# Language-model tower with routed FFN: scattered record without the unrouted sum, accumulating output scatter, the sum made in place later in the step

**Profile.** The page is one execution under the profiler, slowest core; times in us unless marked ns, Lnnn a source line. Parts: engine busy times, 40 slices in busy tenths (PEclk is TensorE's granted clock), DMA queues, the critical chain, the costliest instruction groups (busy, mean ns, idle before and its releaser), DMA issues.

```text
span 884.5 us, 16306 instructions
## 1 busy us (share of the span) xinstructions
PE 798.8 (90%) x5249; PEld 698.4 (79%) x5249; DVE 609.7 (69%) x1558; ACT 583.4 (66%) x1079; POOL 301.2 (34%) x335
## 2 busy tenths in 40 slices
PE   8677899999999999999999999998999999998725
PEld 6466697887979797888879798887979788886725
DVE  4777768586776859687676858676675958766531
ACT  3845768585766859585776859576685858576222
POOL 3213225244343415234342415234341424434030
PEclk9899899999999999999999999999999999999968
DMA  6211202212131212213120211213121221312030
GB/s 187 101 49 32 75 25 66 72 38 101 32 107 22 81 36 66 72 32 107 32 94 25 71 55 43 95 32 107 28 79 31 67 71 32 107 32 104 4 107 13
DMA packets 25582, 55.94 MB, mean 63 GB/s; under 512 B 3862, under 2 KB 12630, under 8 KB 25561
## 3 DMA queue, kind: packets, MB, share of 16 engines
q0 software_dynamic: 9920, 32.88, 12.3%
q1 hardware_dynamic: 15640, 22.80, 8.1%
HBM read 26.21 MB, written 29.46 MB: 63 GB/s over the span
## 4 chain that ended last, share of the span: by engine, by line
PE 31%; DVE 24%; ACT 22%; issue 15%; POOL 4%; DMA 2%; ACTq 0%; POOLq 0%; DVEq 0%; SPq 0%
PE ps L273 7%; PE ps L275 7%; PE ps L274 7%; DVE stats L771 5%; ACT rec L525 3%; DVE gate L885 3%; ACT gate L566 3%; DVE gate L889 3%; ACT scaled L550 3%; DVE v_or_gated_lo L873 2%; ACT v_or_gated_hi L599 2%; POOL rstd L398 2%; DVE gate L871 2%; ACT lq_hi_hi L605 2%; PE ps L1079 2%
## 5 line engine op out<-in xcount | busy, mean ns | idle before, releaser
L398 POOL TENSOR_TENSOR rstd<-arg,neg_half 128x4 f32<-128x4 f32 x48 | 56.4, 1176 | 297.4 <-DVE arg L782 297.4
L599 ACT ACTIVATE v_or_gated_hi<-gate 128x512 fp32r<-128x512 f32 x64 | 40.4, 632 | 109.2 <-DVE gate L871 109.2
L273 PE MATMUL ps<-ys_hi,w_hi 128*128 128x256 f32 x256 | 73.4, 287 | 7.5 <-DVE ys_lo L819 7.4
L389 POOL DMA_INDIRECT rows<-in_table,ids_now x68 | 69.5, 1022 | 19.1 <-issue 18.3
L873 DVE TENSOR_TENSOR v_or_gated_lo<-gate,v_or_gated_hi 128x512 fp32r<-128x512 f32 x64 | 44.4, 693 | 44.7 <-ACT v_or_gated_hi L599 44.7
L273 PE MATMUL ps<-w_o_hi,v_or_gated_hi 128*128 128x256 f32 x256 | 73.6, 288 | 0.0
L274 PE MATMUL ps<-w_o_hi,v_or_gated_lo 128*128 128x256 f32 x256 | 73.6, 287 | 0.0
L576 ACT ACTIVATE act<-ps,early 128x256 f32<-128x256 f32 x128 | 52.8, 463 | 31.2 <-PE ps L275 27.9
L275 PE MATMUL ps<-w_o_lo,v_or_gated_hi 128*128 128x256 f32 x256 | 73.2, 286 | 0.0
L1164 PE MATMUL ps<-w_hi,hid_hi 128*128 128x256 f32 x256 | 71.5, 279 | 1.7 <-DVE hid_lo L824 1.7
L1204 PEld LDWEIGHTS ps<-attnT,v 128*128 128x128 f32 x512 | 68.2, 194 | 5.7
(11 more groups left out here) (169 smaller groups left out, 2629.5 us busy)
## 6 DMA issues: line engine op xcount, KB each, us to landing
sel<-by_rank SPq DMA_DIRECT2D x16, 514.0 KB, 3.6
out<-rec SPq DMA_DIRECT2D x16, 512.0 KB, 2.9
rec<-in_w_w SPq DMA_DIRECT2D x4, 512.0 KB, 6.8
rows<-in_table,ids_now POOLq DMA_INDIRECT x68, 3.8
by_rank<-rec,slot POOLq DMA_INDIRECT x64, 2.8
v<-in_w_v SPq DMA_DIRECT2D x1, 512.0 KB, 3.4
v<-in_w_g SPq DMA_DIRECT2D x1, 512.0 KB, 4.4
late<-in_late SPq DMA_DIRECT2D x1, 512.0 KB
```

What stands on the lines that cost most here:

```text
L273: eng.matmul(o, lhs[0], rhs[0], start=start, stop=False, skip_group_check=shared)
L389: pool.indirect_dma_start(rows[:, t, 0:ROW], None, a["table"], bass.IndirectOffsetOnAxis(ap=ids_now[:, t:t + 1].bitcast(mybir.dt.uint32), ...
L398: done(pool.tensor_tensor(rstd[i][:, :], arg[i][:, :], neg_half[:, :], ALU.pow), f"rstd{i}")
L599: done(sc.activation(gated[0][:, e, :], gate[:, e, :], ACT.Copy), "gated_hi")
```

**Starting point.**

| | before |
|---|---|
| median of 3 runs | 886.13 us (885.12 to 887.68) |
| profiled execution, its own time | 886.27 us |
| its span | 884.5 us |
| mean granted TensorE clock | 0.974 of full |
| busy: TensorE, VectorE, ScalarE, GpSimd | 90%, 69%, 66%, 34% |

**Reference program.**

```python
h = tok(x)                                  # 16 x 512 x 256
h = h + attn(layernorm(h))
y = layernorm(h)                            # hidden states of the FFN block
scores = einsum('bsd,d->bs', y, w_router)
top_scores, top_idx = top_k(scores, 256)
selected = take_along_axis(y, top_idx)
processed = gelu(selected @ W1 + b1) @ W2 + b2
update = sigmoid(top_scores)[:, :, None] * processed
output = y.at[top_idx].add(update)
result = h + output                         # h + y, and + update in 256 rows of each sequence
```

**Modification.** The record loses `base` and has 258 floats. `base` becomes a tile of its own, in which x2 is made too, and ScalarE writes x2 + y over x2 in place, after y. It does so behind the fourth row copy of the next sequence, ahead of its third gated copy, no longer between gates 1 and 2; gates 2 and 3 no longer wait for it. VectorE waits for the store of the previous sum before it writes x2. The FFN result is only scaled by the weight, and the last scatter adds it to the output rows. The scatter to `by_rank` no longer waits for `base`. SyncE's program keeps its order.

```diff
--- before.py
+++ after.py
@@ -41,8 +41,8 @@
 TINY = 2.0 ** -126
 SCORE_SCALE = 2.0 ** 24
 SLOT_TILES = TOP // P
-WEIGHT, TOKEN = 2 * D, 2 * D + 1
-REC = 2 * D + 2
+WEIGHT, TOKEN = D, D + 1
+REC = D + 2
 
 
 
@@ -118,7 +118,6 @@
 
         gate = sb("gate", [P, HC, SEQ])
         qk_act = gate[:, 0:2, :]
-        x2 = gate[:, 2:4, :].rearrange("p a (b d) -> p (a b) d", d=D)
         scaled = sb("scaled", [P, 2, SEQ])
         heads = sb("heads", [P, 2, SEQ])
         lk = sb("lk", [P, TILES, 2, QK], F32R)
@@ -134,8 +133,11 @@
         v_split = gated = v_or_gated
         rec = sb("rec", [P, TILES, REC])
         y = rec[:, :, 0:D]
-        base = rec[:, :, D:2 * D]
-        sel = sb("sel", [P, SLOT_TILES, REC])
+        base = sb("base", [P, TILES, D])[:, :, :]
+        x2 = base
+        by_slot = sb("by_slot", [P, SLOT_TILES * (REC + D)])
+        sel = by_slot[:, 0:SLOT_TILES * REC].rearrange("p (k n) -> p k n", n=REC)
+        final = by_slot[:, SLOT_TILES * REC:].rearrange("p (k n) -> p k n", n=D)
         junk = sb("junk", [P, SEQ])
         junk8 = junk[:, :].bitcast(mybir.dt.uint8)
         pre = sb("pre", [P, TILES, GROUP])
@@ -151,7 +153,6 @@
         ys = pair("ys", [P, DC, TOP])
         act = sb("act", [P, 2, 2 * TOP])
         hid = pair("hid", [P, FC // 2, 2 * TOP])
-        final = sb("final", [P, SLOT_TILES, D])
 
         ps = ctx.enter_context(nc.psum_tensor("ps", [P, 8, 512], F32))
         rel_dram = nc.dram_tensor("rel_scratch", [GROUP, 2 * GROUP], F32, kind="Internal").ap()
@@ -288,10 +289,9 @@
         raw_qk = act[:, :, :].rearrange("p a n -> p (a n)")[:, 0:DC * P].rearrange("p (c n) -> p c n", c=DC)
         raw_v = v[:, 0:2, :]
         raw_g = v[:, 2:4, :]
-        raw_o = sel[:, :, :].rearrange("p k n -> p (k n)")[:, 0:HC * D].rearrange("p (c n) -> p c n", c=HC)
-
-        rec_flat = rec[:, :, :].rearrange("p t n -> p (t n)")
-        rec_half = [rec_flat[:, REC * 2 * i:REC * 2 * i + F] for i in range(2)]
+        raw_o = by_slot[:, 0:HC * D].rearrange("p (c n) -> p c n", c=HC)
+
+        rec_half = [x[:, :, :].rearrange("p t n -> p (t n)")[:, 0:F] for x in (rec, base)]
         raw_1 = [x.rearrange("p (c n) -> p c n", c=1) for x in rec_half]
         raw_2 = [x.rearrange("p (c n) -> p c n", c=FC // 2) for x in rec_half]
         before = scaled[:, 0, 0:P]
@@ -411,7 +411,6 @@
                                         ln2b_all.unsqueeze(1).to_broadcast([P, TILES, D]), ALU.add), "h_plus")
 
             def scatter(b):
-                after(pool, "base", b)
                 after(pool, "slot", b)
                 after(pool, "weight", b)
                 done(pool.tensor_copy(rec[:, :, TOKEN].bitcast(I32), token_rows[:, bass.ds(b * TILES, TILES)]), "token")
@@ -430,7 +429,7 @@
                 for k in range(SLOT_TILES):
                     pool.indirect_dma_start(
                         out, bass.IndirectOffsetOnAxis(ap=sel[:, k, TOKEN:TOKEN + 1].bitcast(mybir.dt.uint32), axis=0),
-                        final[:, k, :], None,
+                        final[:, k, :], None, compute_op=ALU.add,
                     ).then_inc(s_final_put, 16)
 
             gather(0)
@@ -519,8 +518,7 @@
             def make_base(b):
 
                 after(sc, "one_plus", b)
-                stored(sc, b - 1)
-                scattered(sc, b - 1)
+                after(sc, "y", b)
                 for t in range(TILES):
                     done(sc.activation(base[:, t, :], x2[:, t, :], ACT.Identity, bias=shift[2][:, t:t + 1],
                                        scale=one_plus[:, t:t + 1]), "base")
@@ -561,8 +559,6 @@
                 after(sc, "gate_ps", b, e)
                 if e < 2:
                     after(sc, "scaled", b)
-                else:
-                    after(sc, "base", b - 1)
                 done(sc.activation(gate[:, e, :], ps[:, e % 2, :], ACT.Silu, bias=b_g[:, e:e + 1]), "gate")
 
             def take_ys(b):
@@ -655,7 +651,6 @@
                 take_gate(b, 1)
                 if not first:
                     router_tanh(b - 1)
-                    make_base(b - 1)
                 take_lk(b)
                 take_gate(b, 2)
                 take_gate(b, 3)
@@ -673,6 +668,8 @@
                 gated_hi(b, 1)
                 if more:
                     rows_hi(b + 1, 3)
+                if not first:
+                    make_base(b - 1)
                 gated_hi(b, 2)
                 if more:
                     if not first:
@@ -835,8 +832,8 @@
                 sel_loaded(ve, b)
                 final_put(ve, b - 1)
                 for k in range(SLOT_TILES):
-                    done(ve.scalar_tensor_tensor(final[:, k, :], ps[:, 6, half(k)], sel[:, k, WEIGHT:WEIGHT + 1],
-                                                 sel[:, k, D:2 * D], ALU.mult, ALU.add), "final")
+                    done(ve.tensor_scalar(final[:, k, :], ps[:, 6, half(k)], sel[:, k, WEIGHT:WEIGHT + 1], None,
+                                          ALU.mult), "final")
 
             def take_lk(b):
                 after(ve, "lk_hi", b)
@@ -881,6 +878,8 @@
             def tail2(b, p, between=None):
                 after(ve, "rstd1", b)
                 after(ve, "h_plus", b)
+                if p == 0:
+                    stored(ve, b - 1)
                 for t in (2 * p, 2 * p + 1):
                     done(ve.scalar_tensor_tensor(x2[:, t, :], ps[:, 3 + p, half(t)], mv[1][:, t, 0:1], ln2w_all,
                                                  ALU.subtract, ALU.mult), "t2")
```

**After the run.** The kernel now needs 7.1% more time.

The changed kernel took 949.15 us (median of 4 runs, 948.73 to 950.59) against 886.37 us before: ratio 1.0711, 95% interval 1.069 to 1.073, slower by 62.8 us. The profiled span grew from 884.5 to 947.2 us. 949.15 lies above the predicted range of 905 to 945 us; the direction was as forecast, the size was not.

What follows compares the result with a forecast made beforehand. TensorE was taken to be close to the bound in a steady step of about 50.2 us. 14 steps times 2.8 us added 39 us, with shorter loads and the accumulating scatter about cancelling: 925 us, slower, between 905 and 945 us.

Steps and rivals of the forecast that it cites:

- TensorE is close to its bound where the sum is taken away, so at most 0.4 us a step is gained: Ahead of gates 2 and 3: 2.07 us of activations leave, TensorE waited only 0.40 us, gain at most 0.4 us.
- The sum fits at its new place on ScalarE, and the load issued behind its store makes TensorE late: Behind the fourth row copy: ScalarE was idle there; sum ends near 465.5, store issued near 465.6, load near 466.0.
- The transposes come 3.2 us later, 2.8 us a step remain: At the selected records' transposes: load lands near 469.1, TensorE about 3.2 us later; 0.4 us idle returns, leaving 2.8 us.
- The first load and the one in the tail get shorter by about 1 us each, and the adding scatter costs about as much: Outside the 14 steps: first routed load and tail load each about 1 us shorter; accumulating end scatter adds about as much.

**Why it was slower, and why by more than predicted.**

**The main cause.** The load of the selected records is issued by SyncE behind the store of the sum. With the sum made later, SyncE stands at the store until the sum is done, although the records that the load reads are already in DRAM. TensorE reaches the transposes of these records in its fixed order and waits 4.3 us in each of 14 steps (59.7 us in all; the kernel before waited there in one step only, 1.8 us). Shown by two runs: with the load issued ahead of the store and all else of the change kept, the kernel took 880.99 us instead of 949.15; with the sum back at its old place and the issues as they were, 887.09 us.

**"TensorE is close to its bound where the sum is taken away, so at most 0.4 us a step is gained": right in kind, and nearly in size.** Four activations of 2.07 us left ScalarE's path, but TensorE had waited only 0.40 us for the gate behind them. Two kernels in which no step waits for the load show it: with the late sum and the load issued first 880.99 us, with the sum at its old place 887.09 us, 6.1 us or 0.41 us for each of 15 steps. In their traces the steps are 49.6 and 50.2 us, a little more than 0.4 us apart. A chain of waits that runs through 2 us of ScalarE doesn't promise 2 us, since TensorE's own work was next in line.

**"The sum fits at its new place on ScalarE, and the load issued behind its store makes TensorE late": right.** With the load issued ahead of the store the late sum costs nothing (880.99 us), and ScalarE waits another 0.25 us for VectorE ahead of the third gated copy.

**"The transposes come 3.2 us later, 2.8 us a step remain": the step that failed, too small.** It is mis-sized in two places.

- The landing. I put the load's issue 0.4 us after the store's and its landing 3.1 us after its issue, an estimate between 2.6 and 4 us. In a steady step of the changed kernel's trace the two issues were 0.67 us apart and the transposes began 3.47 us after the load's. From the fourth row copy to the transposes it was 6.77 us where it had been 2.51 us. So in place of 3.2 us the delay was 4.26 us, less the 0.4 us by which the row copy had moved ahead, thus 3.9 us. Less the 0.4 us of TensorE's idle time that comes back in the next stretch, about 3.4 us remain: just the lengthening of the step (53.6 against 50.2 us) in a run where TensorE was kept at full clock by extra matmuls through the wait. The store in front is part of it: when SyncE waited for the sum but then issued the load first, the load landed in 2.8 us, TensorE's wait fell to 3.2 us and the kernel took 935.82 us (929.55 to 943.46); its steps at full clock take 52.5 us. So 1.1 us of a wait of 4.3 us is due to the store ahead, and the rest is there because the load can't be issued before the sum is done. The Trainium skill, "DMA: Bandwidth & Descriptors", section "Queues, rings and completion order", says that each DMA engine takes descriptors of one issuing engine's row in ring order. The load's longer landing behind 512 KB of store agrees with that (3.3 against 2.7 to 2.8 us), though no run here looks at the rings.
- The clock. I had no term for it. During the wait TensorE is idle, and in the 3.2 us after it the granted clock is 0.58 where the kernel before had 1.00 at this place: the engine is back for a time at its level of 1.2 GHz. Behind the 14 waits the first 3 us have 0.50 to 0.65. Its busy time grows by 1.2 us a step with the same matmuls. With extra matmuls in the wait the clock stayed at 1.00 and the kernel took 941.98 us, 7.2 us less (the profiled spans differ by 11.5 us). The Trainium skill, "TensorE: Matmul & The Clock Gate", section "HAM oscillation — how this bites in real kernels", describes this pattern: a wait for a DMA between bursts of matmuls throttles the engine, and the next burst starts at half rate. The trace of the changed kernel agrees, with 14 waits of 4.0 to 4.4 us. In the trace of the kernel that waits for the sum and issues the load first it does so only in part: behind 11 of its 14 waits of 3.05 to 3.30 us the first 3 us had 0.50 to 0.72, behind the other three 1.00.

Together, per step: 3.4 us of delay and 0.9 us of clock by the traces, against 2.8 predicted; times 14 that is 60 against 39 us, and with 1.9 us at the tail 62 of the 62.7 us of the two spans.

**"The first load and the one in the tail get shorter by about 1 us each, and the adding scatter costs about as much": roughly right for the sum of them.** The adding scatter alone, put into the kernel before, cost 2.6 us (ratio 1.0027, 1.0015 to 1.0038), of which its trace shows 1.9 us at the tail. The transposes in the tail began 2.6 us after the load's issue in the changed kernel, 3.7 us before; the first load was not shortened in effect, since it too was held up, behind the first store. The changed kernel with the sum back at its old place has that cost and the short record, and stands at the time of the kernel before (887.09 against 887.35 us). So the rest of the change, short record, new tile and the waits that go with them, gives back 2.8 us; no run takes these apart.

**What stays open.** Why the clock behind waits of nearly one length differs. In the kernel that waits for the sum and issues the load first, waits of 3.05 to 3.30 us were followed by steps of 54.5 us (six of 13), 53.2 to 53.8 us (five) and 52.5 us (two): low clock for about 2 us of extra time, for about 1 us, and not at all. Nor is it settled how the 0.9 us of clock a step in the traces of the changed kernel and of the one with extra matmuls goes with the 0.5 us in the timed runs; the profiled run of the latter was its fastest (937.6 us, median 941.98).

**What to carry to other kernels.**

Before work is moved later, follow it to the engine that issues its DMA and read what stands behind that issue in the same program. An issuing engine is an in-order engine too, idle by the profile and yet a gate: here moving 2 us of work that "fitted" held up an unrelated load and cost 68 us against the same kernel with two lines swapped. And a new wait of TensorE of some microseconds is priced with the matmuls after it at a lower clock, read from the granted clock behind a wait of that kind, not with its idle time alone. That price is a range: behind waits of some 3.2 us it was 0 to 2 us here.

**What the hardware showed beyond expectation.**

- A scatter of 128 rows of 1 KB to DRAM occupies GpSimd for 1.7 us when it adds and 1.1 us when it only writes. The tail from the last result to the end grew by 1.9 us with it (10.9 against 9.0 us), also where it was the only thing changed.
- Halving a load from 514 to 258 KB brought its landing from 3.6 to 2.7 us when no store was issued just ahead, and to 3.3 us behind a store of 512 KB issued 0.67 us earlier.
- After 14 waits of TensorE of 4.0 to 4.4 us the granted clock over the next 3 us was 0.50 to 0.65; with extra matmuls in the wait it was 1.00. After 14 waits of 3.05 to 3.30 us it was 0.50 to 0.72 in eleven cases and 1.00 in three, and in six of the eleven it was still 0.50 to 0.58 in the 3 us after those.
